# Two graph layers, their normalisations and the graph's matrices in one block, with the parameter loads issued beside the back transformation

## What was changed

The loads get a function of their own, and SyncE issues them in the block of the back transformation; their targets are allocated before it, and the tensors that the eigenvector stages need until then lie in the room of `WihT` and `WhhT`. The transposes of the parameters stay in a block after it. One block holds both normalisations, both layers and the graph's matrices. A normalisation runs over groups of four batches: group g+1 of the first one stands in the spectral layer's group g, group g-1 of the second one in the spectral layer's group g, and its last group in the second layer's first group. The hardware loops are unrolled and the staging copy on GpSimd is gone. `second` adds the bias to the output product, `hidden` is the activation of the hidden product; `statistics`, `variance` and `coefficients` are the steps of the normalisation, now for one group.

```diff
-def back_transform(nc, sem, psum, ident, V, tau, U, UT):
+def back_transform(nc, sem, psum, ident, V, tau, U, UT, prm, w, raw):
...
-        mk=sem("upper_mask"); ps=sem("bt_ps"); dv=sem("bt_dve")
+        mk=sem("upper_mask"); ps=sem("bt_ps"); dv=sem("bt_dve"); ld=sem("param_loaded")
...
+            @block.sync
+            def _(sp):
+                load(nc,sp,ld,prm,w,raw)
...
-        _,sb=scope()
-        A=UT; V=sb("V",[P,NT,N]); tau=sb("tau",[P,N]); d=sb("d",[P,N]); e=sb("e",[P,N+1]); lam=sb("lam",[P,NT])
+        A=UT; V=wih[:].rearrange("p g k -> p (g k)").rearrange("p (t n) -> p t n",n=N)
+        spare=whh[:].rearrange("p g k -> p (g k)")
+        tau=spare[:,0:N]; d=spare[:,N:2*N]; e=spare[:,2*N:3*N+1]; lam=spare[:,3*N+P:3*N+P+NT]
...
-        back_transform(nc,sem,psum,ident,V,tau,U,UT)
+        w,raw=parameter_tensors(nc,keep,until_arranged,wih,whh)
+        back_transform(nc,sem,psum,ident,V,tau,U,UT,prm,w,raw)
+    return w,raw
...
+def load(nc, sp, ld, prm, w, raw):
+
+    def get(dst,src):
+        sp.dma_start(dst,src).then_inc(ld,16)
+    for t in range(NT):
+        get(w["X"][:,t],prm["x"][:,t*P:(t+1)*P,:].rearrange("b p d -> p b d"))
...
+    sp.wait_ge(ld,NLOADS*16)
...
-                pe.wait_ge(ld,NLOADS*16)
...
-def two_layers(nc, sem, tag, psum, H, M1, W1, b1, bias1, W2, b2row, M2, X=None, HT=None):
+def graph_layers(nc, sem, psum, X, H, U, UT, adj, adjT, deg, w, ones, ident, AhT, bias1, HT):
...
+                def layer(L, g, M1, Wa, Wb, finish):
                     g4=g*GROUP
                     for s,u in order(3):
+                        b=g4+u
                         if s==0:
+                            pe.wait_ge(h_ready[L],(b+1)*NT)
+                            if b>=2: pe.wait_ge(agg_sb[L],b-1)
+                            elif L==GC: pe.wait_ge(agg_sb[SP_],B)
                             for t in range(NT):
+                                ins=nc.tensor.matmul(AGG[u%2][:],H[:,t,b,:],M1[:,t,:],start=t==0,stop=t==NT-1)
+                            ins.then_inc(agg_ps[L],1)
...
+                    if g==1: finish()
...
+                def rowsums():
+                    pe.wait_ge(rowsum_ready,1); pe.wait_ge(y_sb[SP_],NT-1)
+                    for t in range(NT):
+                        ins=nc.tensor.matmul(Y[0][:,t*P:(t+1)*P],rs[:,t:t+1].broadcast_to([P,P]),ident[:],start=True,stop=True)
+                    ins.then_inc(rowsum_ps,1)
+                    pe.wait_ge(bias_ready,1)
+                def inverse_roots():
+                    pe.wait_ge(dis_ready,1); pe.wait_ge(y_sb[GC],NT-1)
+                    for t in range(NT):
+                        ins=nc.tensor.matmul(Y[0][:,t*P:(t+1)*P],gs[:,3,t:t+1].broadcast_to([P,P]),ident[:],start=True,stop=True)
+                    ins.then_inc(dis_ps,1)
+                    pe.wait_ge(row_copied,1)
+                for g in range(NG): layer(SP_,g,U,W1,W2,rowsums)
+                for g in range(NG): layer(GC,g,adjT,Wg0,Wg1,inverse_roots)
...
+                def roots(n, g):
+                    act.wait_ge(var_ready[n],g+1)
+                    nc.scalar.activation(st[:,n,Y_],st[:,n,VAR],ACT.Sqrt).then_inc(root[n],1)
+                def normalise(n, g, u):
+
+                    if u==0: act.wait_ge(coef[n],g+1)
+                    if n==1 and u==0: act.wait_ge(agg_ps[SP_],(g+1)*GROUP)
+                    for t in range(NT):
+                        nc.scalar.activation(H[:,t,g*GROUP+u,:],X[:,t,g*GROUP+u,:],ACT.Relu,bias=st[:,n,NB,t,u:u+1],scale=st[:,n,RS,t,u:u+1]).then_inc(h_ready[n],1)
+                def aggregated(L, b):
+                    u=b%GROUP
+                    act.wait_ge(agg_ps[L],b+1)
+                    if b>=2: act.wait_ge(hid_ps[L],b-1)
+                    elif L==GC: act.wait_ge(hid_ps[SP_],B)
+                    nc.scalar.copy(ag[:,u%2],AGG[u%2][:]).then_inc(agg_sb[L],1)
...
+                roots(0,0)
+                for u in range(GROUP): normalise(0,0,u)
+                for g in range(NG):
+                    if g: roots(1,g-1)
                     for s,u in order(2):
+                        if s==0: aggregated(SP_,g*GROUP+u)
                         else:
+                            hidden(SP_,g*GROUP+u)
+                            if g: normalise(1,g-1,u)
+                    if g+1<NG:
+                        roots(0,g+1)
+                        for u in range(GROUP): normalise(0,g+1,u)
+                for g in range(NG):
+                    if g==0: roots(1,NG-1)
+                    if g==1:
+                        act.wait_ge(deg_ready,1)
+                        nc.scalar.activation(gs[:,1],gs[:,0],ACT.Sqrt).then_inc(deg_root,1)
+                    for s,u in order(2):
+                        if s==0: aggregated(GC,g*GROUP+u)
+                        else:
+                            hidden(GC,g*GROUP+u)
+                            if g==0: normalise(1,NG-1,u)
+                    for j in range(NT):
+                        act.wait_ge(y_ps[GC],g*GROUP+j+1)
+                        nc.scalar.activation(HT[:,g*GROUP+j,:],Y[j%2][:],ACT.Relu).then_inc(y_sb[GC],1)
+                act.wait_ge(y_sb[GC],B)
...
+                statistics(0,0,0,GROUP); variance(0,0); coefficients(0,0)
+                nc.vector.tensor_reduce(rs[:],adj[:],AX.X,ALU.add).then_inc(rowsum_ready,1)
+                for g in range(NG):
                     g4=g*GROUP
+                    if g:
+                        statistics(1,g-1,0,GROUP); variance(1,g-1); coefficients(1,g-1)
+                    for u in range(GROUP):
+                        second(SP_,g4+u,b2row)
+                        if g+1<NG and u<2: statistics(0,g+1,2*u,2*u+2)
+                        if g+1<NG and u==2: variance(0,g+1)
+                    if g==1:
+                        v.wait_ge(rowsum_ps,1)
+                        nc.vector.tensor_scalar(bias1[:],Y[0][:],bg0,None,ALU.mult).then_inc(bias_ready,1)
+                    if g+1<NG: coefficients(0,g+1)
+                    for j in range(NT):
+                        v.wait_ge(y_ps[SP_],g4+j+1)
+                        xs=X[:,j,g4:g4+GROUP,:].rearrange("p u d -> p (u d)")
+                        nc.vector.tensor_tensor(xs,xs,Y[j%2][:],ALU.add).then_inc(y_sb[SP_],1)
+                    v.wait_ge(y_sb[SP_],g4+GROUP)
+                g=NG-1
+                statistics(1,g,0,GROUP); variance(1,g); coefficients(1,g)
+                nc.vector.tensor_scalar(gs[:,0],deg[:],1.0,None,ALU.add).then_inc(deg_ready,1)
+                v.wait_ge(bias_ready,1)
+                for g in range(NG):
+                    g4=g*GROUP
+                    if g==1:
+                        v.wait_ge(deg_root,1); v.wait_ge(deg_ready,1)
+                        chain(nc.vector.reciprocal(gs[:,2],gs[:,1]))
+                        chain(nc.vector.tensor_tensor(gs[:,2],gs[:,2],gs[:,0],ALU.mult))
+                        chain(nc.vector.tensor_tensor(gs[:,2],gs[:,2],gs[:,1],ALU.add))
+                        chain(nc.vector.tensor_scalar(gs[:,2],gs[:,2],0.5,None,ALU.mult))
+                        nc.vector.reciprocal(gs[:,3],gs[:,2]).then_inc(dis_ready,1)
+                        v.wait_ge(agg_ps[SP_],B)
+                        for t in range(NT):
+                            q.inc(nc.vector.tensor_copy(AhT[:,t,:],adjT[:,t,:]))
                     for s,u in order(2):
+                        b=g4+u
                         if s==0:
+                            v.wait_ge(hid_ps[GC],b+1)
+                            if b>=2: v.wait_ge(hid_sb[GC],b-1)
+                            nc.vector.tensor_tensor(hb[:,u%2],HID[u%2][:],bias1[:],ALU.add).then_inc(hid_biased,1)
+                        else: second(GC,b,bg1row)
+                    if g==1:
+                        v.wait_ge(gm,q.at())
+                        for t in range(NT):
+                            q.inc(nc.vector.tensor_tensor(AhT[:,t,t*P:(t+1)*P],AhT[:,t,t*P:(t+1)*P],ident[:],ALU.add))
+                        v.wait_ge(dis_ps,1)
+                        nc.vector.tensor_copy(row[:],Y[0][:]).then_inc(row_copied,1)
+                        v.wait_ge(row_copied,1); v.wait_ge(gm,q.at())
+                        for t in range(NT):
+                            q.inc(nc.vector.scalar_tensor_tensor(out=AhT[:,t,:],in0=AhT[:,t,:],scalar=gs[:,3,t:t+1],in1=row[:],op0=ALU.mult,op1=ALU.mult))
+                v.wait_ge(gm,q.at())
...
-def graph_matrices(nc, sem, psum, ident, adj, adjT, deg, bg0, AhT, bias1):
...
-        load_parameters(nc,sem,psum,ident,args,w)
+        arrange_parameters(nc,sem,psum,ident,w,raw)
+        until_arranged.close()
         X=w["X"]; H=sb("h",[P,NT,B,D]); cols=w["cols"]
         HTf=H[:].rearrange("p t b d -> p (t b d)").rearrange("p (b n) -> p b n",n=N)
-        layernorm_relu(nc,sem,"_0",X,H)
-        two_layers(nc,sem,"_spectral",psum,H,U,w["L0_gnn_W1"],cols[:,32:33],None,w["L0_gnn_W2"],w["L0_gnn_b2"],UT,X=X)
         AhT,bias1=U,sb("bias1",[P,N])
```

(118 more changed lines are left out.)

113 lines of the change are left out of this document (13 added, 100 removed).

## The computation

```python
h = jnp.maximum(_layernorm(x, axis=-1), 0.0)
# layer 0, U = eigenvectors of the normalised Laplacian of adj
agg = jnp.einsum('mn,bnd->bmd', U.T, h)
x = x + jnp.einsum('nm,bmd->bnd', U, jax.nn.relu(agg @ W1 + b1) @ W2 + b2)
h = jnp.maximum(_layernorm(x, axis=-1), 0.0)
# layer 1
h = jax.nn.relu(jnp.einsum('ts,bsh->bth', adj, h @ Wg0 + bg0))
h = jax.nn.relu(jnp.einsum('ts,bsh->bth', adj, h @ Wg1 + bg1))
# ... then four LSTM passes over h, x = x + h
# layer 2 uses A_hat = (adj + I) * dinv[:, None] * dinv[None, :]
# layer 3 is causal attention
```

## Baseline

| | |
|---|---|
| median of three runs | 5398.45 us |
| lowest, highest | 5396.17, 5398.45 us |
| profiled execution, its own time | 5396.48 us |
| span of the profile | 5394.8 us |
| TensorE (PE) busy | 3495.0 us (65%) |
| VectorE (DVE) busy | 3915.1 us (73%) |
| ScalarE (ACT) busy | 1587.0 us (29%) |
| GpSimd (POOL) busy | 51.0 us (1%) |
| mean granted TensorE clock | 0.665 |

### Profiler output for the unedited kernel

How to read it: one execution, slowest core, us unless ns; L and a number is a source line. 1 busy time by engine, 2 the same in 40 slices (tenths; PEclk the granted TensorE clock), 3 DMA queues, 4 the chain that set the end, 5 groups by cost and what they waited for, 6 DMA issues and landing times. The chain is left out here.

```text
span 5394.8 us, 59748 instructions
## 1 busy us (share of the span) xinstructions
PE 3495.0 (65%) x10777; PEld 2194.7 (41%) x10777; DVE 3915.1 (73%) x24175; ACT 1587.0 (29%) x5422; POOL 51.0 (1%) x82
## 2 busy tenths in 40 slices
PE   4766667777766678864766664410547877885757
PEld 3555555566555577731222222200323333322334
DVE  7888888888899988888988899999433222214354
ACT  2444443333333333321222220000011253324454
POOL 0000000000000000000000000000000000000000
PEclk6555555555555555567877776655679998997889
DMA  0000000000000000000000000000020000000000
GB/s 8 1 1 1 1 1 1 1 1 1 1 1 1 1 1 1 1 1 0 1 0 1 0 0 0 1 0 0 0 54 0 0 0 0 0 0 0 0 12 20
DMA packets 14127, 15.74 MB, mean 3 GB/s; under 512 B 571, under 2 KB 10214, under 8 KB 13798
## 3 DMA queue, kind: packets, MB, share of 16 engines
q1 hardware_dynamic: 13798, 12.48, 0.8%
HBM read 8.28 MB, written 4.19 MB: 2 GB/s over the span
## 5 line engine op out<-in xcount | busy, mean ns | idle before, releaser
L227 PE MATMUL ps<-dot_parts,ones 128*128 128x2 f32 x766 | 224.9, 363 | 440.1 <-DVE dot_parts L400 440.1
L227 PEld LDWEIGHTS ps<-dot_parts,ones 128*128 128x128 f32 x766 | 192.1, 312 | 614.6 <-DVE dot_parts L400 614.6
L210 PE MATMUL ps<-ident,vectors 128*128 128x128 f32 x1148 | 342.4, 436 | 110.8 <-DVE vectors L452 110.8
L1337 PE MATMUL ps<-h_features,WihT 128*128 x504 | 295.6, 747 | 49.9 <-ACT gates_skip L1368 27.2
L584 ACT ACTIVATE sturm_signs<-sturm_products,sign_bias 128x576 bf16<-128x576 f32 x160 | 123.9, 774 | 689.0 <-DVE products_mark L640 689.0
L275 ACT ACTIVATE refl<-ps,tiny 128x1 f32<-128x1 f32 x511 | 133.4, 261 | 536.7 <-PE ps L220 350.0
L352 DVE CUSTOM_DVE_ANT_0 products<-ps,UT 128x511 f32<-128x511 f32 (+58 forms) x589 | 257.6, 479 | 34.0 <-PE ps L210 30.9
L630 DVE TENSOR_TENSOR sturm_products<-x_times_p,e_times_p 128x64 f32<-128x64 f32 x1280 | 279.5, 218 | 0.0
L613 DVE TENSOR_TENSOR x_times_p<-sturm_products,ps 128x64 f32<-128x64 f32 x1120 | 247.0, 221 | 38.2
L352 DVE CUSTOM_DVE_ANT_0 products<-ps,U 128x499 f32<-128x499 f32 (+62 forms) x559 | 239.6, 470 | 23.6 <-PE ps L210 21.1
L551 PE MATMUL ps<-points,ident 128*128 128x512 f32 x320 | 214.4, 759 | 64.1 <-DVE points_mark L599 64.1
(11 more groups left out here) (498 smaller groups left out, 9126.4 us busy)
## 6 DMA issues: line engine op xcount, KB each, us to landing
out_dram<-x SPq DMA_DIRECT2D x16, 256.0 KB, 2.3
adj<-in_adj_dram SPq DMA_DIRECT2D x1, 1024.0 KB, 5.6
l2w_in<-in_L_gnn_W_dram SPq DMA_DIRECT2D x2, 128.0 KB
Wqkv<-in_L_gnn_Wqkv_dram SPq DMA_DIRECT2D x1, 192.0 KB
L_gnn_W<-in_L_gnn_W_dram SPq DMA_DIRECT2D x2, 64.0 KB
L_gnn_Wg<-in_L_gnn_Wg_dram SPq DMA_DIRECT2D x2, 64.0 KB
x<-in_x_dram SPq DMA_DIRECT2D x4, 0.5 KB
L_gnn_Wo<-in_L_gnn_Wo_dram SPq DMA_DIRECT2D x1, 64.0 KB
```

The source lines that it names most:

```text
L210: ins=nc.tensor.transpose(XR[:,t*P:(t+1)*P],XG[:,t,X_:X_+1].broadcast_to([P,P]),ident[:])
L227: nc.tensor.matmul(dots(m),ones[:],dp[:],start=True,stop=True).then_inc(dot_ps,1)
L1337: ins=nc.tensor.matmul(shaped(bank(u,g)),WihT[:,(p-1)*4+g,:],nodes(j*2+u,s),start=True,stop=s==0)
```

## Forecast, written ahead of the run

TensorE idling at block boundaries, 113.5 us, was taken as the loss; 3 + 8.5 + 8.5 + 1.5 = 21.5 us remain, so 92 us saved: 5398 - 92 = 5306 us, range 5285 to 5336 eight times in ten.

## Timing with the edit

New time over old: 0.9823, so faster.

The changed kernel takes 5301.55 us (median of four runs, 5299.86 to 5303.29), the kernel before, on the same chip, 5397.31 us (5395.73 to 5398.45): 95.8 us less, a ratio of 0.9823 with a 95% interval of 0.9806 to 0.984. The forecast was 5306 us, with a range of 5285 to 5336 us.

A forecast was written before the change was run, and what follows sets the result against it.

The forecast's parts named there:

- The loads: Behind the back transformation: loads issued a stage earlier leave about 3 us of TensorE's 36.4 us wait.
- The first normalisation: Ahead of the spectral layer: one group instead of four tiles leaves about 8.5 us of the 34.2 us wait.
- The boundary between the layers: Waits of 38.1 and 4.8 us go; second normalisation and most graph matrices run under the layers.
- What is given back: After each spectral group ScalarE's root delays the first aggregate's copy: 2.1 us lost four times, 8.5 us.
- The two broadcasts: In the two groups with index 1 TensorE waits for VectorE: about 5.5 us for both, against 4 us before.
- The way to the other side: ScalarE's two normalisations, some 13 us more per spectral group; eight groups growing so give near 5410 us; slower 0.03.

## Review

### Why the prediction was right, and in which steps it was off

The main cause of the outcome, 5397.3 to 5301.6 us, is that three long stretches in which TensorE had nothing to do were cut: it waited 36.4, 34.2 and 38.1 us in them before, and 3.4, 10.0 and 2.4 us after. Between the same landmarks of the two traces the loads' stretch lost 33.3 us, the first normalisation's 24.7 us and the stretch between the two layers, with the graph's matrices and the second normalisation, 47.0 us. That is 105 us, of which the layers took back 11 us. (A layer runs over four groups, 0 to 3, of four batches each.)

**The loads: right.** The prediction left about 3 us of a wait of 36.4 us. TensorE's wait there is 3.4 us, for the block's entry and not for a transfer. With the loads alone put back behind the back transformation the wait was 35.2 us and the kernel 32.7 us slower. Where they run now they do not slow the work beside them: from its first VectorE copy to its last the back transformation takes 103.8 us with them and 103.7 us without. That it ends 2.2 us later than before comes mostly of its start, where the granted clock is 0.50 and was 1.00 before, and whether the loads have a part in that is not shown. The Trainium skill, "DMA: Bandwidth & Descriptors", section "Rules for kernel authors", has the rule: issue the transfer early, compute, and wait on its semaphore late. By that rule, the trace agrees: 33 us saved.

**The first normalisation: right, 1.5 us short.** About 8.5 us were to remain of 34.2 us; 10.0 us remain, from the last transpose to the first aggregate, because the layer now starts after four batches' statistics, one short coefficient chain and four activations. No run takes this step back alone; its share is read from the two traces.

**The boundary between the layers: the size is right, the reason only half.** The prediction had the 38.1 and 4.8 us of waits go because the second normalisation and the graph's matrices run under the layers, and they went. But of the second normalisation it is not the overlap with the spectral layer that pays. When it was taken out of the spectral layer, so that its first group stood bare between the layers, the boundary took 8.7 us more (16.04 against 7.30 us), the three spectral groups gave back 8.4 us, and the kernel was 95.75 us faster than the one before, against 95.8 us for the change as made. When instead all four groups had to be ready before the second layer's first matmul, TensorE waited 40.5 us instead of 8.5 and the kernel was 30.5 us slower. What brought most of the gain is the release after one group. Between the last spectral addition and the second layer's first bias addition lie 54.2 us in the kernel before, 47.4 us with all four groups first, 16.0 us with the release after one group and 7.3 us in the changed kernel. So 6.8 us come from the rest of the change there (fewer blocks, the graph's matrices elsewhere, four groups in place of four tiles, which no run separates), 31.4 us from the early release, and 8.7 us from the overlap, which the spectral groups lost again. The overlap is worth something only once it is freed of what it delays: with the square root moved behind the copy the kernel gained another 11.7 us.

**What is given back: the place was right, the price incomplete.** The prediction said that ScalarE's square root, standing ahead of the copy of the first aggregate, would delay it by 2.1 us in four groups, 8.5 us in all. The wait of TensorE rose from 0.67 to 2.4 us, 1.7 us each, 6.9 us in all. What the step left out is the clock: in three of the four groups the granted clock is 0.72 or 0.73 in the 4 us with the wait and 0.84 or 0.85 in the next 4, and there the group is longer again, by 1.6 us in the two spectral groups and 0.7 us in the second layer's. With the root moved behind the copy the wait was 0.7 us, the clock 1.00, the spectral groups went from 40.4, 41.1 and 41.0 us to 38.7, 37.7 and 37.7, and the kernel was 11.7 us faster (8.9 us straight from the medians); the trace shows 10.8 us in these groups and at the start of the second layer. So the term is 11 us, not 8.5. The Trainium skill, "PSUM — Partial Sum Buffer", section "Engine vs sequencer instructions", states that ScalarE's queue is strictly first in, first out; the trace agrees, as the copy, whose input was there at 4025.6 us, starts at 4027.38, right behind the root.

**The two broadcasts: over-priced.** About 5.5 us were put down for the row sums and the inverse roots. Group 1 of the spectral layer is 0.96 us longer than its neighbours once the root is out of the way, and group 1 of the second layer 39.79 us against 38.38: 2.4 us together. The two errors, 2.3 us too little and 3.1 us too much, nearly cancel, which is luck.

**A term that was missing.** With the measured terms, 3.4, 10.0 and 10.8 us and the broadcasts' 2.4 less the forecast's 4 us, the same sum gives 90.9 us saved, where 93.3 us (the spans) to 95.8 us (the medians) were measured. The forecast priced waits, and not what a long wait leaves behind it: behind the wait of 38.1 us the eight matmuls of the second layer's first aggregate ran 6.71 us, with a granted clock of 0.50 in the 4 us from 4197 us, and without that wait they run 3.60 us. These 3.1 us make it 94 us. That 92 us were forecast is so in part the cancelling of errors.

**The way to the other side** that the prediction named, ScalarE's added work of some 13 us per group making every group longer, did not come. With the root moved, groups 2 and 3 are back at 37.7 us with the same work in them as in the changed kernel, and group 1, with the row sums, at 38.7 us.

### What to carry to other kernels

Where a layer waits for a whole pass over its input, try first to release it after the first group of batches: here that was worth 31 us. Running the pass under the layer before must be charged with what it delays there, and here came out at nothing until one instruction was moved. On an engine that works in order, an instruction that waits for a late result must not stand ahead of one whose input is ready and for which TensorE waits: one line moved was worth 11.7 us here. And a wait of TensorE is not priced by its length alone: look at the granted clock in the windows right behind it.

### What the runs showed of the hardware

TensorE's clock can fall after quite short waits. In the changed kernel, waits of 2.42, 2.41 and 2.41 us were followed by a hidden product of 2.07 or 2.08 us instead of 1.12 us, with part of the time at 1.2 GHz; an equal wait of 2.40 us in another group left the clock at 2.4 GHz. Behind waits of 1.5 us in groups 0 and 1 of the second layer it stayed at 1.00. Where such a wait was stretched to 2.18 us, the granted clock was 0.56 and 0.59 in the two windows of 4 us from just before its end, and the closing product took 15.89 instead of 14.00 us. In another group of the same kernel the clock stayed at 1.00 behind a wait of 2.18 us. Which group keeps its clock is not fixed by the group's work: in the changed kernel it is spectral group 1, whose hidden product took 1.12 us; with the loads alone put back it is spectral group 2, and in group 1 the product took 2.05 us, behind waits of 2.42 us in both. What decides it was not tried.

The work behind a long wait was slower as well. Behind 38.1 us of it the first aggregate of the second layer took 6.71 us, and 3.60 us where the wait was gone; the spectral layer's first aggregate still has a wait of 10.0 us ahead of it in the changed kernel and takes 5.84 us.
